# Attention rounds of one pair of quads, transposes in 64-row halves, and one evacuation for two banks

### Which function is being tuned?

```python
def _ln(x, g, b):                       # over the last axis
    return (x - mean) * rsqrt(var + 1e-5) * g + b
def _attn(x, ctx, Wq, Wk, Wv, Wo, bo):  # 16 heads of 64 (of 8 in the model called thin)
    q, k, v = heads(x @ Wq), heads(ctx @ Wk), heads(ctx @ Wv)
    p = softmax(einsum('bihd,bjhd->bhij', q, k) * scale)
    return einsum('bhij,bjhd->bihd', p, v) @ Wo + bo
x = x + _attn(_ln(x), _ln(x), ...)      # self
x = x + _attn(_ln(x), context, ...)     # cross
x = x + ffn(_ln(x))                     # 512 hidden, GELU, in two models gated
```

### What was edited?

Rounds are reordered on all engines: weigh one pair's values, transpose the next pair's probabilities in one block, then compute scores three pairs ahead, then projections. A quad's transposes are done in two halves of 64 rows; the halves of both quads share a bank, and one activation evacuates both banks. Chunks of queries and keys go through three banks, and three of the eight are evacuated by ScalarE, five by VectorE. GpSimd rather than VectorE splits the next attention's weights. The group before a feed-forward stage has an order of its own.

```diff
+ACT_CHUNKS, DVE_CHUNKS = (0, 3, 6), (1, 2, 4, 5, 7)
...
+        def halves(bank):
+            return bank[:, :, :].rearrange("p (q a) (b s) -> p q (a b) s", q=2, s=64)
...
-        pT_ps = [psum(f"pT_ps{i}", [128, 4, 128]) for i in range(2)]
+        pT_both = psum("pT_both", [128, 2, 512])
+        pT_ps = [pT_both[:, i, :].rearrange("p (a b) -> p a b", a=4) for i in range(2)]
...
         def qk_bank(c):
-            return (qk_ps, o_ps)[c % 2]
+            return (qk_ps, y_ps, o_ps, qk_ps, y_ps, o_ps, qk_ps, y_ps)[c]
...
 # GpSimd, in a group
+                    normalise(Q + 6, 6, a.keys)
+                    normalise(Q + 7, 7, a.keys)
+                    if part is not None and following is not None:
+                        split_part(following, part, par)
...
 # ScalarE
             def evacuate_pT(Q, q, keys):
-                act.wait_ge(pT_in_psum, Q + 1)
-                nc.scalar.activation(pT[0:keys, q % 4, :, :], pT_ps[q % 2][0:keys, :, :], ACT.Copy)\
-                    .then_inc(pT_ready, 1)
+                act.wait_ge(pT_in_psum, Q + 2)
+                dst = pT[0:keys, q % 4:q % 4 + 2, :, :].rearrange("p q h (half s) -> p half (q h) s", half=2)
+                nc.scalar.activation(dst, pT_both[0:keys, :, :].rearrange("p half (n s) -> p half n s", s=64),
+                                     ACT.Copy).then_inc(pT_ready, 2)
...
 # TensorE
             def transpose_probs(Q, q, keys):
-                pe.wait_ge(probs_ready, Q + 1)
-                for h in range(4):
-                    m = nc.tensor.transpose(pT_ps[q % 2][0:keys, h, :], probs[:, q % 4, h, 0:keys], ident[:, :])
-                m.then_inc(pT_in_psum, 1)
+                hold(pe, probs_ready, Q + 2, pe_held)
+                for odd in range(2):
+                    for h in range(4):
+                        for half in range(2):
+                            rows = slice(half * 64, half * 64 + 64)
+                            m = nc.tensor.transpose(halves(pT_ps[half])[0:keys, odd, h, :],
+                                                    probs[rows, q % 4 + odd, h, 0:keys], ident[rows, rows])
+                m.then_inc(pT_in_psum, 2)
...
 # TensorE, a group that another attention group follows
+                    pe.wait_ge(v_ready, v_after)
+                    weigh_values(a, n, 0, par)
                     transpose_probs(Q + 2, 2, a.keys)
...
                     scores(a, n + 3, 3, par)
...
+                    qk(0)
+                    pe.wait_ge(y_taken, y_before + 1)
+                    qk(1)
+                    pe.wait_ge(outT_ready, n + 2)
+                    qk(2)
+                    pe.wait_ge(act_qk_ready, act_before + b.qk_count(0))
+                    qk(3)
+                    pe.wait_ge(dve_qk_ready, dve_before + b.qk_count(2))
+                    weigh_values(a, n + 1, 2, par)
                     transpose_probs(Q + 4, 4, a.keys)
...
+                    scores(b, n + 4, 4, 1 - par)
+                    if not b.thin:
+                        qk(4)
+                        pe.wait_ge(outT_ready, n + 3)
+                        qk(5)
+                        qk(6)
+                        pe.wait_ge(dve_qk_ready, dve_before + b.qk_count(4))
+                        qk(7)
+                        pe.wait_ge(dve_qk_ready, dve_before + b.qk_count(5))
+                    weigh_values(a, n + 2, 4, par)
                     transpose_probs(Q + 6, 6, a.keys)
...
+                    scores(b, n + 5, 5, 1 - par)
+                    v(0, qk_ps)
+                    project_out(a, g * GB, n + 2, 0)
+                    v(1, qk_ps)
+                    weigh_values(a, n + 3, 6, par)
+                    transpose_probs(Q + 8, 8, b.keys)
+                    scores(b, n + 6, 6, 1 - par)
...
+                    v(2, qk_ps)
+                    pe.wait_ge(outT_ready, n + 5)
+                    v(3, o_ps)
+                    pe.wait_ge(hT_affine, hT_done)
+                    project_out(a, g * GB + 1, n + 4, 1)
```

More of the change, by code:

```diff
@@ L53, in __init__, with qk_count, qk_step, qk_by_act @@
         self.counts = CH // self.chunks
+    def qk_count(self, c):
+        of_engine = ACT_CHUNKS if c in ACT_CHUNKS else DVE_CHUNKS
+        mine = [k for k in of_engine if k < self.chunks]
+        return len(of_engine) if c == mine[-1] else mine.index(c) + 1
+    def qk_step(self, c):
+        of_engine = ACT_CHUNKS if c in ACT_CHUNKS else DVE_CHUNKS
+        return self.qk_count(c) - max([self.qk_count(k) for k in of_engine if k < c] + [0])
+    def qk_by_act(self, g):
+        return (self.number * NG + g) * len(ACT_CHUNKS)
+    def qk_by_dve(self, g):
+        return (self.number * NG + g) * len(DVE_CHUNKS)
     def head_of(self, quad, h):
@@ L418, in normalise_first, with split_part, part @@
             def normalise_first(a):
-                for q in range(4):
+                for q in range(6):
                     normalise(a.number * 64 + q, q, a.keys)
+            def split_part(a, matrix, half):
+                hold(pool, w_loaded, (a.number + 1) * (16 * QKV_DMAS), pool_held)
+                cols = slice(half * 512, half * 512 + 512)
+                def part(t):
+                    return t.rearrange("p a n -> p (a n)")
+                raw = part(w_raw[:, bass.ds(matrix, 1), cols])
+                hi = part(w_hi[:, a.slot, bass.ds(matrix, 1), cols])
+                lo = part(w_lo[:, a.slot, bass.ds(matrix, 1), cols])
+                nc.gpsimd.tensor_copy(hi, raw).then_inc(w_hi_ready, 1)
+                pool.wait_ge(w_hi_ready, a.number * W_PARTS + matrix * 2 + half + 1)
+                nc.gpsimd.tensor_tensor(lo, raw, hi, ALU.subtract).then_inc(w_split, 1)
             def attention(a, nxt):
@@ L427, in attention, with group @@
                     zero_wo(FRONT[5], 2)
-                def group(g, last_pair, last):
+                following = next_attention(a, nxt)
+                def group(g, par, last_pair, last, part=None):
                     Q = a.number * 64 + g * QUADS
                     b = nxt if last else a
-                    for q in range(4, 8):
-                        normalise(Q + q, q, a.keys)
+                    on = isinstance(b, Attention)
+                    normalise(Q + 6, 6, a.keys)
+                    normalise(Q + 7, 7, a.keys)
+                    if part is not None and following is not None:
+                        split_part(following, part, par)
+                    if on:
+                        normalise(Q + 8, 8, b.keys)
+                        normalise(Q + 9, 9, b.keys)
                     bias_ahead(a.stage, g, last_pair, nxt)
-                    if isinstance(b, Attention):
-                        for q in range(8, 12):
+                    if on:
+                        for q in range(10, 14):
                             normalise(Q + q, q, b.keys)
                 with pool.Fori(0, NG // 2 - 1) as p:
-                    group(p * 2, False, False)
-                    group(p * 2 + 1, False, False)
+                    group(p * 2, 0, False, False, p)
+                    group(p * 2 + 1, 1, False, False, p)
                     inverse_deviation(a.stage + 1, p)
@@ L589, in feed_forward, with activate @@
                 act.wait_ge(hb_ready, f.number + 1)
[L591 to L608, removed]
+            def activate(f, g, par):
+                for c in range(FC):
+                    n = f.number * 32 + g * FC + c
+                    act.wait_ge(hidden_in_psum, n + 1)
+                    if f.gated:
+                        at_least(act, hid_ready, n - 1)
+                        nc.scalar.activation(linear[:, c % 2, :], flat(pT_ps[c % 2])[:, 0:GN], ACT.Identity,
+                                             bias=hb[:, c:c + 1])
+                    b = FC + c if f.gated else c
+                    dst = gate[:, c % 2, :] if f.gated else hid[:, par, c, :]
+                    src = flat(score_ps[c % 2])[:, 0:GN] if f.gated else hidden_bank(g, c)
+                    nc.scalar.activation(dst, src, ACT.Gelu, bias=hb[:, b:b + 1])\
+                        .then_inc(gate_ready if f.gated else hid_ready, 1)
+            def feed_forward(f, nxt):
+                if f.gated:
+                    take_biases(f)
+                    activate(f, 0, 0)
+                for g in range(1, NG):
+                    activate(f, g, g % 2)
                 if nxt is not None:
@@ L701, in take_hT @@
                 nc.vector.tensor_tensor(h_lo[:, par, :], hT[:, :], h_hi[:, par, :], ALU.subtract).then_inc(hT_ready, 1)
+            def take_hT(st, g, par, bank=qk_ps):
+                shape_hT(st, g, bank)
+                split_hT(st, g, par)
             def add_y(st, b, count):
@@ L729, in inverse_sum, with evacuate_qk, evacuate_v @@
                 nc.vector.reciprocal(rinv[:, q % 4, :], sums[:, q % 4, :]).then_inc(rinv_ready, 1)
-            def evacuate_odd_qk(a, g, par, c, bank):
```

(192 more changed lines are left out.)

236 lines of the change are left out of this document (79 added, 157 removed).

### Where does the old version spend its time?

The page is one execution under the profiler, slowest core; times in us unless marked ns, Lnnn a source line. Parts: engine busy times, 40 slices in busy tenths (PEclk is TensorE's granted clock), DMA queues, the critical chain, the costliest instruction groups (busy, mean ns, idle before and its releaser), DMA issues.

```text
span 3147.2 us, 90565 instructions
## 1 busy us (share of the span) xinstructions
PE 3011.3 (96%) x29824; PEld 2673.2 (85%) x29824; DVE 2171.8 (69%) x5332; ACT 2191.5 (70%) x9028; POOL 1195.8 (38%) x1324
## 2 busy tenths in 40 slices
PE   7999999889899999999999999999899999999998
PEld 6888887777788888888888888888888888888888
DVE  6777767777776777666677666777666776767665
ACT  5777767767767777667777567777577777677775
POOL 2333354434433333443333333333333333333332
PEclk9999999999999999999999999999999999999999
DMA  3000000010000000000000000000000000000000
GB/s 103 0 4 2 0 1 11 0 30 5 17 18 1 21 8 4 21 8 0 21 8 17 8 9 20 8 1 17 16 1 20 8 0 21 11 0 1 1 0 15
DMA packets 39456, 36.21 MB, mean 12 GB/s; under 512 B 13008, under 2 KB 33744, under 8 KB 39088
## 3 DMA queue, kind: packets, MB, share of 16 engines
q1 hardware_dynamic: 39216, 33.14, 3.8%
HBM read 32.09 MB, written 1.05 MB: 11 GB/s over the span
## 4 chain that ended last, share of the span: by engine, by line
PE 62%; ACT 17%; issue 9%; DVE 9%; POOL 2%; DVEq 1%; ACTq 0%; DMA 0%; POOLq 0%; SPq 0%
ACT probs L503 13%; PE y_ps L1027 11%; PE score_ps L992 9%; PE o_ps L1013 8%; PE pT_ps L1001 8%; DVE negmax L724 4%; PE qk_ps L950 3%; PE o_ps L950 3%; PE qk_ps L951 3%; PE qk_ps L952 3%; PE o_ps L951 3%; PE o_ps L952 3%; PE y_ps L950 2%; POOL probs L409 2%; ACT v_sb L493 1%
## 5 line engine op out<-in xcount | busy, mean ns | idle before, releaser
L503 ACT ACTIVATE probs<-score_ps,negmax 128x128 f32<-128x128 f32 (+1 forms) x3584 | 1270.9, 384 | 752.1 <-DVE negmax L724 725.1
L409 POOL TENSOR_TENSOR probs<-probs,rinv 128x480 f32<-128x480 f32 (+1 forms) x896 | 910.9, 1017 | 1685.7 <-DVE rinv L729 1685.7
L503 ACT ACTIVATION_READ_ACCUMULATOR probs<-score_ps,negmax 128x1 f32 x3584 | 810.2, 226 | 0.0
L724 DVE TENSOR_REDUCE negmax<-score_ps 128x4 f32<-128x480 f32 (+1 forms) x896 | 595.0, 666 | 37.0 <-issue 19.1
L1001 PE MATMUL pT_ps<-ident,probs 128*128 128x128 f32 (+1 forms) x3584 | 535.7, 278 | 25.1 <-POOL probs L409 25.0
L992 PE MATMUL score_ps<-qkT 64*128 64x120 f32 (+3 forms) x7168 | 520.3, 284 | 28.6 <-ACT probs L503 18.7
L509 ACT ACTIVATE pT<-pT_ps 120x512 f32<-120x512 f32 (+1 forms) x896 | 529.3, 615 | 22.0 <-PE pT_ps L1001 15.7
L992 PEld LDWEIGHTS score_ps<-qkT 64*128 64x128 f32 (+1 forms) x7168 | 436.3, 187 | 115.9 <-issue 50.6
L1013 PE MATMUL o_ps<-pT,v_sb 120*64 120x128 f32 (+3 forms) x7168 | 489.6, 279 | 7.5 <-ACT pT L509 7.5
L1001 PEld LDWEIGHTS pT_ps<-ident,probs 128*128 128x128 f32 (+1 forms) x3584 | 400.0, 139 | 91.6 <-issue 43.5
L1013 PEld LDWEIGHTS o_ps<-pT,v_sb 120*64 120x64 f32 (+3 forms) x7168 | 379.5, 133 | 61.5 <-ACT pT L509 7.4
(11 more groups left out here) (112 smaller groups left out, 4760.4 us busy)
## 6 DMA issues: line engine op xcount, KB each, us to landing
w_raw<-L_xattn_w_qkv SPq DMA_DIRECT2D x12, 512.0 KB, 4.5
w_raw<-L_xattn_w_kv SPq DMA_DIRECT2D x8, 384.0 KB, 5.3
wo_sb<-L_xattn_w_sa_o SPq DMA_DIRECT2D x8, 256.0 KB
w_raw<-L_xattn_w_q SPq DMA_DIRECT2D x4, 512.0 KB, 3.6
wo_sb<-L_xattn_w_ca_o SPq DMA_DIRECT2D x8, 256.0 KB
obias<-out_biases SPq DMA_DIRECT2D x1, 1408.0 KB, 11.9
w_raw<-L_xattn_Wq SPq DMA_DIRECT2D x2, 512.0 KB, 4.6
wo_sb<-L_xattn_Wo SPq DMA_DIRECT2D x4, 256.0 KB
```

The lines of the kernel that those rows point to most:

```text
L409: nc.gpsimd.tensor_tensor(p, p, r, ALU.mult).then_inc(probs_ready, 1)
L503: e = nc.scalar.activation(probs[:, q % 4, h, 0:keys], score_bank(q)[:, h, 0:keys], ACT.Exp, bias=negmax[:, q % 4, h:h + 1], accum_out=sum ...
L724: nc.vector.tensor_reduce(negmax[:, q % 4, :], score_bank(q)[:, :, 0:keys], AX.X, ALU.max, negate=True).then_inc(negmax_ready, 1)
```

### How fast was the old version?

| | before |
|---|---|
| median of three executions | 3147.47 us |
| profiled execution / its span | 3149.02 / 3147.2 us |
| granted TensorE clock (mean) | 0.996 |
| VectorE busy | 2171.8 us (69%) |
| ScalarE busy | 2191.5 us (70%) |
| GpSimd busy | 1195.8 us (38%) |
| chain that ended last: TensorE / ScalarE / issue / VectorE | 62% / 17% / 9% / 9% |

### Faster or slower?

Faster: a run takes 5.9% less time than it did.

| | before | after |
|---|---|---|
| median | 3148.02 us | 2963.8 us (2959.53 to 2965.67) |
| ratio, 95% interval | | 0.9412 (0.9396 to 0.9429) |
| span of the profiled execution | 3147.2 us | 2961.0 us |
| TensorE busy | 3011.3 us | 2825.3 us |
| span less TensorE busy | 135.9 us | 135.7 us |

The change takes 184 us off. All of it came out of TensorE's busy time (186 us less); TensorE's idle time is the same to 0.2 us. The mean granted clock fell a little, so the clock has no part in the gain.

The account below looks back on a forecast made before the run. The prediction took TensorE, busy 3011.3 of 3147.2 us, as the bound. Shorter transposes save 67 us, idle changes about cancel and evacuation counts nothing: 3147 - 67, about 3080 us, range 2990 to 3190.

Parts of the forecast that it names:

- That TensorE bounds the kernel: Whole span: TensorE busy 3011.3 of 3147.2 us, so only shorter TensorE blocks or filled gaps pay.
- That idle time would change little on balance: TensorE's 136 us idle: perhaps 35 us of waits go, new waits take about as much back.
- That the wide evacuation and the other work off TensorE count for nothing: ScalarE, VectorE, GpSimd: one 1024-column evacuation for two of 615 ns counted nothing; GpSimd's weight split fits its idle time.
- That a pair's sixteen halves would take about 0.72 us in place of 0.87, 67 us in all,: Probability transposes on TensorE: halves side by side save 0.15 us a pair, times 448, or 67 us.
- The guess: Size of the transposes' saving, 0.15 us a pair, put between no saving (loading the probabilities bounds it) and half.
- The sum: Whole kernel: 3147 - 67, about 3080 us, the transposes' saving being the only net term.
- The rival with 3250 us,: Transposes priced per instruction: sixteen halves cost 1.10 us instead of 0.87, 103 us more; chance of slower 0.28.

### Why the kernel became faster, and why the prediction missed the size

The change made the kernel 5.9% faster, 3148.0 to 2963.8 us; 3080 us had been forecast, with a range from 2990 us, so the direction was right and the size far too small. The main cause is that the 64-row halves of the transposes run side by side in TensorE's two row halves (rows 0 to 63 and 64 to 127 of its array), directly ahead of score matmuls that use the array in the same way. The transposes of the probabilities cost TensorE 425 us before, with what they add to the projections behind them, and 251 us after; that is 174 of the 186 us of busy time that went. Neither the halves nor the new order of blocks is enough by itself. In the table, a change of shape is a step of TensorE from one to another of three kinds of work, on the full array, on at most 64 of its rows, and on at most 64 of its columns, counted over the whole trace:

| | transposes of 128 rows | transposes in 64-row halves |
|---|---|---|
| old order, a pair's transposes in one block | 3156.8 us, 1360 changes of shape | 3177.8 us, 1964 changes |
| new order | 3174.3 us, 1778 changes | 2963.8 us, 1368 changes |

Point by point:

- **That TensorE bounds the kernel** held: its busy time fell by 186 us, the span by 186 us, and its idle time stayed at 136 us.
- **That idle time would change little on balance** (some waits fall, new ones come) held as well: the wait for normalised probabilities fell from 25.0 to 7.5 us, and the weighing got a new wait of 25.4 us for VectorE to empty a bank.
- **That the wide evacuation and the other work off TensorE count for nothing** held for the evacuation: with two evacuations of 512 columns the kernel took 2963.0 us. GpSimd's new work was not tried by itself; the profile shows no added wait for it.
- **That a pair's sixteen halves would take about 0.72 us in place of 0.87, 67 us in all,** was the step that failed. They take 0.55 us, 34 ns apiece, which by the same reckoning is 0.32 x 448 = 143 us. The guess lay between no saving and half, and the sixteen came out below two thirds. Two halves start 4 ns apart and the next two 62 ns later, so two streams run at once. With the eight of one row half ahead of the eight of the other, the streams overlap only in part, and the kernel took 3085.2 us, 121 us more.
- **The sum had no term for what a block costs its neighbours.** The 0.87 us of one block was too low a price for the full-row transposes: over the whole trace before they cost 0.95 us a pair, with the projections that they lengthen, and the halves cost 0.56 us a pair after. With full-row transposes put back in the new order the kernel took 3174.3 us, so there the halves are worth 210 us. A full-row block between the weighing and the scores takes 1.03 us and the scores behind it 1.09 us, while the halves take 0.55 us and the scores behind them 1.04. With full rows and the scores moved ahead of the transposes in two of four rounds, so that full-row projections follow the transposes, the kernel took 3141.2 us: 33 us less, 0.16 us for each of 208 pairs.
- **The rival with 3250 us,** a price per instruction as in the scores (69 ns), did not come: a half costs 34 ns.

What a change of shape costs can be read from the timeline of the kernel before (start, length, instructions):

```profile
1509.42 0.28 PE L952 MATMUL qk_ps<-h_hi,w_hi 128*128 128x256 f32 x1
1509.54 0.60 PE L1001 MATMUL pT_ps<-ident,probs 128*128 128x128 f32 x4
...
1512.00 0.28 PE L952 MATMUL qk_ps<-h_hi,w_hi 128*128 128x256 f32 x1
1512.20 1.16 PE L992 MATMUL score_ps<-qkT 64*128 64x128 f32 x16
```

By the starts, the last matmul of a 256-column projection takes 0.12 us when full-row transposes follow (median of 181 places) and 0.21 us when scores follow (92 places). The first instruction behind a change can be longer too: the first full-row transpose takes 0.11 us behind projections and 0.16 us behind weighing. Together that is about 0.15 us. The exchange of full rows and scores agrees: it took away 208 changes and 31 us of busy time, 0.15 us each.

A count of such changes goes with the table. The kernels before and after have nearly the same number (1360 and 1368; 60 more after, if steps between 64 and 32 rows count too), so the new order did not gain by fewer of them; it kept the halves from adding many more. In the old order many halves stand between full-row projections, which adds 604 changes, and TensorE's busy time fell by only 45 us. In the new order full rows between weighing and scores have 410 changes more than halves there, and the halves save 228 us of busy time. A price of 0.18 us for a change and a saving of 154 us by the halves themselves would give both; these are estimates, two numbers from two differences, and only the exchange of full rows and scores tested the price by a run. In the old order the halves also ran into their input: TensorE waited 79.2 us for normalised probabilities instead of 32.2, and its idle time rose from 143 to 203 us, which ate the 45 us of busy time that they saved.

The Trainium skill states both halves of this. "TensorEngine Tiling (Array Packing)", section "Key Properties", says that different tiles load weights and multiply in parallel, and that a change of tiling mode drains TensorE. This case's traces agree with the first: two halves in different row halves start 4 ns apart and cost 34 ns each. They fit the second, 0.21 against 0.12 us ahead of a change of shape, though no run here shows that what takes this time is a drain.

What stays open: in every kernel here with 64-row transposes each row half also writes a bank of its own, so whether halves that share a bank would run side by side was not tried. Scores two and three pairs ahead were not compared with all else equal. How much of the loss of the halves in the old order is waits and how much changes of shape is read from the trace alone; the mean granted clock was also a little lower there, 0.989 against 0.994 with full rows, which by these means is at most 16 us, an estimate, of the 21 us between the two. By 0.15 us a change, the new order with full rows should have cost 63 us of busy time over the kernel before; it cost 42 us, and what gave back the rest is not known.

### What carries over to other kernels?

Where TensorE is busy throughout, cost a block together with its neighbours: count how often a round changes between full-row, 64-row and 64-column use of the array, and put blocks of one shape next to each other. A full-row operation can be cut into two halves that run side by side, alternating between row halves and banks, if it stands beside other 64-row work and its inputs are ready well ahead; tried alone in the old order, the same cut gained nothing. Test a change of shape and the order that it needs together, and read a block from its start to the next one's start, in the order in which it will stand.

### What did the runs show of the hardware?

Two 64-row transposes with 64 moving columns, one in each row half and each half with its own bank, start 4 ns apart, and the next two 62 ns later; with their edges two take 69 ns together. Full transposes of 128 columns follow each other at 109 ns inside a block, and eight ahead of scores take 1.03 us, 129 ns each. Sixteen halves in sequence, one row half first, took about 0.8 us instead of 0.55, and there a score on the free row half started before transposes that come ahead of it in the program. A change between full-array, 64-row and 64-column work cost about 0.15 us of busy time in the run that only exchanged two blocks. An evacuation of 1024 columns from two banks took 1.03 us, 0.2 us less than two of 512 columns.
